# Slot feed-forward of a vision tower: slots in pairs on 64-column tiles, with row and column tiles for dispatch and mixing

## What was changed

- Slots go through the loop in 32 pairs. For fc1 and fc2 the even slot's matmul writes partitions 0 to 63 and the odd slot's 64 to 127, alternating; Gelu, transposes and copies then act on 128 partitions. The loop is written out, and fc1 reads `yT` itself, without GpSimd's copy.
- Weights are loaded a pair at a time into five buffers of each kind (ten slots). The outputs are stored as pairs and read back in five parts, the first 32 of the image axis on partitions 0 to 63 and the other 32 on 64 to 127.
- Dispatch: contraction over 32 tokens (two images) on four row tiles. Mixing: contraction over 128 (64 slots, two images), 32 tokens as columns, on four column tiles; its bias matmuls come first.
- The prologue scales the tokens ahead of the logits, computes logits transposed, and shares copies and sums between VectorE and ScalarE. The small inputs are loaded in the Mamba stage. In `position`, `encoder`, `experts` nothing changes.

```diff
 SLOTS, F = 64, 768
 FC = F // P
-WR = 4
+NPAIR = SLOTS // 2
+PAIRS_IN = 5
+Y_BUFS = 3
+HTILES = HT
+CHUNKS = (8, 16, 24, 29, NPAIR)
...
-        w1 = [sb(f"ffn_w1_{i}", [HD2 + 1, 2, F]) for i in range(WR)]
-        w2 = [sb(f"ffn_w2_{i}", [P, FC, D]) for i in range(WR)]
+        w1 = [sb(f"ffn_w1_{i}", [HD2 + 1, 2, 2, F]) for i in range(PAIRS_IN)]
+        w2 = [sb(f"ffn_w2_{i}", [P, 2, FC, D]) for i in range(PAIRS_IN)]
...
         @block.sync
+            def load_w1(p):
+                c = p % PAIRS_IN
+                need(sp, fc1_done, p - PAIRS_IN + 1)
+                src = a["ffn_w1"][2 * p:2 * p + 2, :, :].rearrange("s (p k) f -> p s (k f)", k=2)
+                sp.dma_start(w1[c][0:HD2, :, :, :].rearrange("p s k f -> p s (k f)"), src).then_inc(w1_in[c], 16)
+                sp.dma_start(w1[c][HD2:HD2 + 1, :, 0, :], a["ffn_b1"][2 * p:2 * p + 2, :].unsqueeze(0)).then_inc(w1_in[c], 16)
+
+            def load_w2(p):
+                c = p % PAIRS_IN
+                need(sp, fc2_done, p - PAIRS_IN + 1)
+                src = a["ffn_w2"][2 * p:2 * p + 2, :, :].rearrange("s (p c) d -> p s (c d)", c=FC)
+                sp.dma_start(w2[c][:, :, :, :].rearrange("p s c d -> p s (c d)"), src).then_inc(w2_in[c], 16)
+
+            def store(p):
+                sp.wait_ge(y2_ready, p + 1)
+                sp.dma_start(y_dram[2 * p:2 * p + 2, :, :].rearrange("s b d -> (s b) d"), y2[p % Y_BUFS][:, :]).then_inc(y_out[p % Y_BUFS], 16)
+
+            def collect(lo, hi):
+                for c in range(Y_BUFS):
+                    sp.wait_ge(y_out[c], 16 * len(range(c, hi, Y_BUFS)))
+                for par in range(2):
+                    rows = slice(par * SLOTS + 2 * lo, par * SLOTS + 2 * hi)
+                    sp.dma_start(y2s[rows, :, :], y_dram[2 * lo:2 * hi, par * HIMG:(par + 1) * HIMG, :]).then_inc(y_in, 16)
...
         @block.tensor
+            for q in range(4):
...
+                for m in range(2):
+                    for t in range(2):
+                        for r in range(4):
+                            rows = slice(r * 32, (r + 1) * 32)
+                            at = (2 * m + t) * P
+                            mm = nc.tensor.matmul(rounds[q % 2][r][0:HD2, at:at + P], xn[rows, 2 * q + t, m:D:2],
+                                                  disp2[rows, 2 * q + t, :, :].rearrange("p a s -> p (a s)"), start=True, stop=True)
+                mm.then_inc(y_full, 1)
...
+            def fc1(p):
+                j, c = p % 2, p % PAIRS_IN
+                need(pe, gelu_done, p - 1)
+                pe.wait_ge(w1_in[c], 32 * (p // PAIRS_IN + 1))
+                for lo, hi in ((0, 512), (512, F)):
+                    for k, rows in ((0, HD2 + 1), (1, HD2)):
+                        for s in range(2):
+                            mm = nc.tensor.matmul(big[j][s * IMG:(s + 1) * IMG, lo:hi], yT[0:rows, k, 2 * p + s, :], w1[c][0:rows, s, k, lo:hi],
+                                                  start=(k == 0), stop=(k == 1))
+                mm.then_inc(fc1_done, 1)
+
+            def turn(p):
+                j = p % 2
+                pe.wait_ge(gelu_done, p + 1)
+                for k in range(FC):
+                    if k % 3 == 0:
+                        need(pe, gT_ready, 2 * (p - 1) + k // 3 + 1)
+                    at = k // 3 * 512 + k % 3 * P
+                    mm = nc.tensor.transpose(mid[:, at:at + P], g[j][:, k:F:FC], kept.ident[:, :])
+                    if k % 3 == 2:
+                        mm.then_inc(t_done, 1)
+
+            def fc2(p):
+                j, c = p % 2, p % PAIRS_IN
+                need(pe, y2_ready, p - 1)
+                pe.wait_ge(w2_in[c], 16 * (p // PAIRS_IN + 1))
+                for k in range(FC):
+                    if k % 3 == 0:
+                        pe.wait_ge(gT_ready, 2 * p + k // 3 + 1)
+                    for s in range(2):
+                        at = slice(s * IMG, (s + 1) * IMG)
+                        mm = nc.tensor.matmul(low[j][at, 0:D], gT[j][:, k, at], w2[c][:, s, k, :], start=(k == 0), stop=(k == FC - 1))
+                mm.then_inc(fc2_done, 1)
...
+            def combined(t, src, first):
+                for b in range(4):
+                    n = 4 * t + b
+                    at = slice(b * 32, (b + 1) * 32)
+                    mm = nc.tensor.matmul(outs[t][at, 0:D], comb_bd[:, n * 32:(n + 1) * 32], src(n), start=first, stop=not first)
+                return mm
 
             for t in range(NT):
...
+                combined(t, lambda n: kept.b2[:, :], True)
+            pe.wait_ge(y_in, 32 * len(CHUNKS))
             for t in range(NT):
...
+                combined(t, lambda n: y2s[:, n, :], False).then_inc(out_full, 1)
```

More of the change, by code:

```diff
@@ L951, in slot_experts @@
[L951 to L955, removed]
-        bn = sb("ffn_bn", [P, NT, 8])
+        g = [sb(f"ffn_g{i}", [P, F]) for i in range(2)]
+        gT = [sb(f"ffn_gT{i}", [P, FC, P]) for i in range(2)]
+        y2 = [sb(f"ffn_y2_{i}", [P, D]) for i in range(Y_BUFS)]
@@ new lines, in slot_experts @@
+        bn = sb("ffn_bn", [P, NT, 8])
+        work = y2s[:, :, :].rearrange("p b d -> p (b d)")
+        xnT = work[0:HD2, 0:2 * TOK].rearrange("p (k n) -> p k n", k=2)
+        disp = work[0:SLOTS, 2 * TOK:3 * TOK].rearrange("p (b t) -> p b t", t=SEQ)
+        lts = work[0:SLOTS, 3 * TOK:4 * TOK]
+        disp2 = work[:, 4 * TOK:5 * TOK].rearrange("p (t a s) -> p t a s", a=2, s=SLOTS)
+        xn, tok, sqr = kept.r, kept.n, kept.n
+        spare = kept.n[:, :, :].rearrange("p t d -> p (t d)")
@@ L957, in slot_experts @@
+        comb = spare[:, 0:NT * SLOTS].rearrange("p (t s) -> p t s", s=SLOTS)
+        comb2 = spare[:, NT * SLOTS:3 * NT * SLOTS].rearrange("p (t a s) -> p t a s", a=2, s=SLOTS)
+        comb_bd = kept.r[:, :, :].rearrange("p t d -> p (t d)")[:, 0:TOK]
         big = [bank(f"ffn_big{i}", (P, 1024)) for i in range(2)]
-        mid = [bank(f"ffn_mid{i}") for i in range(2)]
+        mid = bank("ffn_mid", (P, 1024))
         low = [bank(f"ffn_low{i}") for i in range(2)]
-        w1_in = [sem(f"ffn_w1_in{i}") for i in range(WR)]
@@ L975, in slot_experts @@
-        LOOPS = SLOTS // WR - 1
+        rounds = ((mid[:, 0:512], mid[:, 512:1024], low[0][:, :], low[1][:, :]),
+                  (big[0][:, 0:512], big[0][:, 512:1024], big[1][:, 0:512], big[1][:, 512:1024]))
+        outs = (mid[:, 0:512], mid[:, 512:1024], big[1][:, 0:512], big[1][:, 512:1024],
+                big[0][:, 0:512], big[0][:, 512:1024], low[0][:, :], low[1][:, :])
+        w1_in = [sem(f"ffn_w1_in{i}") for i in range(PAIRS_IN)]
+        w2_in = [sem(f"ffn_w2_in{i}") for i in range(PAIRS_IN)]
@@ new lines, in slot_experts @@
+        y_out = [sem(f"ffn_y_out{i}") for i in range(Y_BUFS)]
+        y_in = sem("ffn_y_in")
+        y_dram = nc.dram_tensor("ffn_y_scratch", [SLOTS, IMG, D], F32, kind="Internal").ap()
+        half_set, ones_set, pow_asked, pow_done, dve_steps = (sem(f"ffn_{n}") for n in ("half_set", "ones_set", "pow_asked", "pow_done", "dve_steps"))
+        slots_ready, slT_full, slT_ready, xn_ready, sums_ready = (sem(f"ffn_{n}") for n in ("slots_ready", "slT_full", "slT_ready", "xn_ready", "sums_ready"))
@@ L977, in _ @@
         @block.sync
         def _(sp):
[L979 to L1004, removed]
@@ new lines, in collect @@
+            def collect(lo, hi):
[4 more added lines that the diff above has]
+                    sp.dma_start(y2s[rows, :, :], y_dram[2 * lo:2 * hi, par * HIMG:(par + 1) * HIMG, :]).then_inc(y_in, 16)
+            for p in range(PAIRS_IN):
+                load_w1(p)
+                load_w2(p)
+            for p in range(NPAIR + 2):
+                if p + PAIRS_IN < NPAIR:
+                    load_w1(p + PAIRS_IN)
+                if p >= 2:
+                    if p - 2 + PAIRS_IN < NPAIR:
+                        load_w2(p - 2 + PAIRS_IN)
+                    store(p - 2)
+                    for lo, hi in zip((0,) + CHUNKS, CHUNKS):
+                        if p == min(hi + 3, NPAIR + 1):
+                            collect(lo, hi)
@@ L1010, in _ @@
         @block.gpsimd
         def _(pool):
[L1012 to L1019, removed]
-                pool.wait_ge(pow_asked, k + 1)
[L1021 to L1035, removed]
@@ new lines, in _, with power @@
+            nc.gpsimd.memset(half[:, :], -0.5).then_inc(half_set, 1)
+            pool.wait_ge(half_set, 1)
+            def power(k, t, n):
+                pool.wait_ge(pow_asked, k + 1)
+                need(pool, pow_done, k)
+                nc.gpsimd.tensor_tensor(t, t, half[0:n, 0:1].broadcast_to([n, t.shape[1]]), ALU.pow).then_inc(pow_done, 1)
+            power(0, st[:, 0, :], P)
+            power(1, sst[:, 0:1], SLOTS)
+            power(2, st[:, 1, :], P)
+            pool.wait_ge(pow_done, 3)
@@ L1037, in _ @@
+            nc.gpsimd.memset(yT[HD2:HD2 + 1, 0, :, :], 1.0).then_inc(ones_set, 1)
+            pool.wait_ge(ones_set, 1)
+            for h in range(2):
```

(165 more changed lines are left out.)

228 lines of the change are left out of this document (53 added, 175 removed).

## What the kernel has to compute

```python
xn = _rms_norm(x, norm_weight, RMS_EPS)
tok = _l2_normalize(xn)
sl = _l2_normalize(slots) * scale[:, None]
logits = jnp.einsum('sd,btd->bst', sl, tok)
dispatch_w = jax.nn.softmax(logits, axis=-1)
combine_w = jax.nn.softmax(logits, axis=-2)
y = jnp.einsum('btd,bst->bsd', xn, dispatch_w)
y = jnp.einsum('sio,bsi->bso', fc1_weight, y) + fc1_bias
y = jax.nn.gelu(y, approximate=False)
y = jnp.einsum('sio,bsi->bso', fc2_weight, y) + fc2_bias
out = jnp.einsum('bsd,bst->btd', y, combine_w)
```

## Where the time went without the edit

| | before |
|---|---|
| median of 3 runs | 2585.2 us (2584.1 to 2591.39) |
| profiled execution: time / span | 2587.61 us / 2585.1 us |
| mean granted TensorE clock | 0.891 |
| busy over the span: PE, PEld, DVE, ACT, POOL | 83%, 52%, 60%, 34%, 23% |
| instructions | 36975 |
| DMA over the span | 164.49 MB, mean 64 GB/s |

### Profiler output for the unedited kernel

The page is one execution under the profiler, slowest core; times in us unless marked ns, Lnnn a source line. Parts: engine busy times, 40 slices in busy tenths (PEclk is TensorE's granted clock), DMA queues, the critical chain, the costliest instruction groups (busy, mean ns, idle before and its releaser), DMA issues. The chain is left out here.

```text
span 2585.1 us, 36975 instructions
## 1 busy us (share of the span) xinstructions
PE 2133.9 (83%) x13796; PEld 1346.3 (52%) x13796; DVE 1547.8 (60%) x2763; ACT 871.8 (34%) x1342; POOL 605.0 (23%) x520
## 2 busy tenths in 40 slices
PE   5866767675648999998758999999999999995596
PEld 5732222222224666667436666666666566663375
DVE  3757989989943111111137777877777777874332
ACT  3023535353403111110014545545454545451011
POOL 0005444445420000000011322323132322323101
PEclk9967878887868999995779999999999999997698
DMA  6010000000032777762130101110011101100584
GB/s 173 1 27 0 1 0 0 0 0 0 1 77 71 222 216 222 216 197 51 39 75 2 38 2 38 38 38 25 14 38 38 38 2 38 38 2 15 158 254 139
DMA packets 56954, 164.49 MB, mean 64 GB/s; under 512 B 13431, under 2 KB 30059, under 8 KB 56075
## 3 DMA queue, kind: packets, MB, share of 16 engines
q1 hardware_dynamic: 56042, 160.97, 22.3%
q0 software_dynamic: 768, 1.57, 0.2%
HBM read 153.27 MB, written 9.24 MB: 63 GB/s over the span
## 5 line engine op out<-in xcount | busy, mean ns | idle before, releaser
L1702 PE MATMUL enc_g<-s_enc_h1T,s_enc_w 96*128 96x512 f32 x576 | 262.4, 606 | 15.6 <-ACT s_enc_h1T L1532 15.6
L511 POOL TENSOR_TENSOR s_mam_dbu<-s_mam_dtu,s_mam_b 128x1536 f32<-128x1536 f32 x64 | 221.3, 3461 | 190.3 <-ACT s_mam_b L559 110.0
L812 DVE TENSOR_TENSOR_SCAN s_mam_state<-mam_da,s_mam_dbu 128x512 f32<-128x512 f32 x192 | 220.6, 1204 | 46.5 <-ACT mam_da L599 23.7
L1489 POOL TENSOR_TENSOR s_enc_var<-s_enc_var,s_enc_neg_half 128x2 f32<-128x2 f32 x96 | 67.1, 699 | 743.8 <-DVE s_enc_var L1826 743.8
L701 PE MATMUL mam_y<-s_mam_hc,s_kept_ident 128*128 128x512 f32 x384 | 222.3, 726 | 0.7 <-DVE s_mam_hc L818 0.7
L599 ACT ACTIVATE mam_da<-s_mam_dt,s_mam_decay 128x480 f32<-128x480 f32 x192 | 124.0, 660 | 251.1 <-DVE s_mam_state L812 244.4
L1712 PE MATMUL enc_g<-s_enc_w,s_enc_gT 128*128 128x192 f32 x1152 | 199.6, 330 | 0.9 <-ACT s_enc_gT L1570 0.9
L1778 DVE TENSOR_SCALAR s_enc_kbd<-s_enc_kT,s_kept_head_rows 96x512 f32<-96x512 f32 x192 | 187.2, 1042 | 18.6 <-ACT s_enc_kT L1540 18.6
L1638 PE MATMUL enc_g<-s_enc_hT,s_enc_w_qkv 96*96 96x512 f32 x384 | 172.7, 603 | 20.4 <-ACT s_enc_hT L1532 14.4
L1712 PEld LDWEIGHTS enc_g<-s_enc_w,s_enc_gT 128*128 128x128 f32 x1152 | 185.9, 190 | 6.0 <-issue 1.7
L1702 PEld LDWEIGHTS enc_g<-s_enc_h1T,s_enc_w 96*128 96x128 f32 x576 | 106.8, 192 | 146.5 <-issue 146.5
(11 more groups left out here) (310 smaller groups left out, 3880.7 us busy)
## 6 DMA issues: line engine op xcount, KB each, us to landing
s_ffn_w<-ffn_w SPq DMA_DIRECT2D x128, 576.0 KB, 3.9
s_enc_w<-enc_w SPq DMA_DIRECT2D x24, 576.0 KB, 8.4
s_moe_wi<-moe_wi SPq DMA_DIRECT2D x23, 576.0 KB, 5.5
s_moe_wo<-moe_wo SPq DMA_DIRECT2D x23, 576.0 KB, 5.4
s_tok_x<-x_grid SPq DMA_DIRECT2D x6, 1296.0 KB, 12.7
s_enc_rows<-enc_rows SPq DMA_DIRECT2D x12, 576.0 KB, 6.7
s_enc_w_qkv<-enc_w_qkv SPq DMA_DIRECT2D x12, 432.0 KB, 3.6
ffn_y_scratch<-s_ffn_y SPq DMA_DIRECT2D x64, 48.0 KB, 3.5
```

Of the source, the lines that this page charges most:

```text
L511: nc.gpsimd.tensor_tensor(dbu[s % 2][:, :, :], dtu[n % 2][:, :, :], b_sb[s % 2][:, :].unsqueeze(1).broadcast_to([P, CI, HTOK]), ALU.mult). ...
L812: nc.vector.tensor_tensor_scan(state[s % 2][:, c, :], da_bank[q % 2][:, :], dbu[s % 2][:, c, :], 0.0, ALU.mult, ALU.add).then_inc(scanned, 1)
L1702: mm = nc.tensor.matmul(ring.bank(use)[:, :], w_1[f // 2 % 2][:, j, m * P:(m + 1) * P], h1T[:, j, :], start=(j == 0), stop=(j == 1))
```

## Forecast, written ahead of the run

Weight traffic was to bound the changed loop: 312 us from 747 to near 1059, then 33 us of tail, ending the stage near 1092 instead of 1235, 143 us less: 2442 us, predicted as 2440, range 2395 to 2485.

## Timing with the edit

Run time went down by 4.8%.

| | before | after |
|---|---|---|
| median | 2585.19 us (2584.1 to 2591.39, 4 runs) | 2458.57 us (2453.55 to 2478.76, 4 runs) |
| profiled execution: time / span | 2587.61 / 2585.1 us | 2478.76 / 2477.0 us |
| mean granted TensorE clock | 0.891 | 0.876 |

The ratio is 0.9517, with a 95% interval from 0.9469 to 0.9565: 4.8% faster, about 125 us.

What follows compares the result with a forecast made beforehand.

Steps and rivals of the forecast that it cites:

- The loop was bound by TensorE: In the feed-forward loop before the change: TensorE busy throughout at full clock, about 5.6 us a slot, 360 us for 64.
- Tiles on the two column halves overlap: In the changed loop: a pair of slots costs about 5.7 us instead of 11.3, so 32 pairs take 185 us.
- Then the weights set the pace: In the changed loop: 81 MB at 260 GB/s take 312 us, from 747 us to last weights near 1059.
- The shorter prologue: Ahead of the loop: some 20 us shorter, hidden under the weight traffic, with ten slots of buffers keeping the queue full.
- Last pairs, read-back, mixing and normalising: Behind the last weights: these together take 33 us, so the stage ends near 1092 instead of 1235 us.
- The strongest way to a slower kernel: In the loop: 64-column tiles don't overlap, waits drop the clock to 0.8; loop 450 us, kernel about 2615; slower 0.03.

## Afterwards

### Why the prediction was right, and which term of it was mis-sized

The main cause of the outcome: the change halves TensorE's time for a pair of slots, from 11.26 to 5.69 us, so that the feed-forward loop goes from being set by TensorE to being set by the transfer of its 75.5 MB of weights, and it stops there. In the two traces the stage became 104 us shorter: 45 in the loop, 38 behind it (fewer mixing matmuls on column tiles, most of the outputs read back early) and 21 in the prologue; these three are read from the traces, and none of them was run alone. With three quarters of the weights of all but the first five pairs left out, the changed kernel takes 2351.6 us instead of 2458.6; with twice the output buffers it takes 2463.8, the same.

- *Forecast 2440 us (2395 to 2485), measured 2458.6.* The direction, the new bottleneck and the range held; the time came out 19 us above the forecast.
- *The loop was bound by TensorE, 5.6 us a slot.* Right: it took 362.4 us for 64 slots.
- *Tiles on the two column halves overlap; a pair costs 5.7 us.* Right: 5.69 us wherever weights were there, and in the kernel with a quarter of the weights for the whole loop (185.3 us for 32 pairs).
- *Then the weights set the pace: 81 MB at 260 GB/s from 747 us, the last landing near 1059.* Right in kind, and this is the term that was mis-sized. In the profiled execution the last weights landed at 1094.4 us, 230 GB/s from the first load at 741.9: 352 us instead of 312. That execution was 20 us above the median; if those 20 us belong here, the median stands for 332 us and 244 GB/s, an estimate, and the 20 us over 312 are the forecast's miss. The 260 lay above both stretches of the kernel before that it was read from, 241 GB/s at full share and 254 at a share of 0.89; with these the transfer would have been put at 319 to 336 us. And the changed kernel reads its outputs back in five parts, four during the loop, which the forecast had counted only as bytes, 3.1 of 81 MB. With one read-back after the loop the median is 2432.3 us, 26 less. In the changed kernel's trace the rate goes from 252 to 216 GB/s at the first read-back and stays between 188 and 240, where the other's has 283 to 298; the first is the slowest execution of its kernel and the second the fastest of its own.
- *The shorter prologue, about 20 us, is hidden under the traffic.* Right on its length (21 us), wrong on hiding it. Ten slots of buffers, 11.8 MB, were full after about 43 us (742 to 785), and the prologue now takes 42.4: the queue stays full only because the prologue is shorter. At 784 to 788 us the DMA share is 0.22: the queue had nothing left to do. A prologue of the old length would have left it idle that much longer; this was read from the trace and not run. The other side was run: with buffers for four slots the kernel takes 2493.4 us, 35 more, since the queue idles through most of the prologue.
- *Last pairs, read-back, mixing and normalising take 33 us after the last weights.* Right: 33.5 us (1094.4 to 1127.9). After the last output copy it is 27.2 us instead of 65.1. Mixing against the read-back data now takes 5 us of TensorE, 1115.4 to 1120.2, where it began at 1181.9 and had its last sum read at 1228.5 before.
- *The strongest way to a slower kernel: no overlap, and the clock at 0.8.* The matmuls did overlap, and the clock did fall, to between 0.74 and 0.83, once TensorE waited for weights. It cost nothing that can be seen: at 0.75 a pair would take about 7.6 us (5.69/0.75), and from 850 us on its output copies mostly came 10 to 16 us apart. And with all of one slot's matmuls ahead of the other's a pair takes 8.22 us, not 11.3: that kernel measured 2460.4 us.

So of the 104 us that the stage lost in the two traces, 59 came from the prologue and the tail and 45 from the loop, where TensorE's own time fell by 177 us (362.4 to 185.3). The rest of the loop's gain was turned into waiting for memory. The overlap of the two column halves, the most visible part of the change, is worth nothing here beyond what slot-after-slot order in pairs already gives: 2458.6 against 2460.4 us.

Left open: how read-backs in the loop cost more than their bytes. With them the 4608-byte packets took 320 ns in the changed kernel's trace, and 222 ns with one read-back after the loop. But with the same read-backs they took 302 ns with at most four large loads under way, 261 ns with ten and all of one slot's matmuls ahead of the other's, and 214 ns where the queue ran empty in between (share 0.85). So neither the read-backs alone nor the depth of the queue explains them.

### What to carry to other kernels

When a change halves the time of the engine that sets a loop, divide the loop's bytes by the rate of a saturated stretch first, and by no higher one: where that quotient is longer than the engine's new time, it is the forecast, and what lies before and behind the loop may be worth as much. A wait on a buffer's store under a full queue says little about the buffer; double the buffers once and see whether the time moves. Small extra transfers woven into a saturated stream are to be timed and not counted as bytes: here reading back in parts saved 4.5 us behind the loop in the traces and cost 26 us in all. And before two traces are compared, see where each execution stands among the times of its kernel: here two that were 66 us apart stood for medians 26 us apart.

### What the runs showed of the hardware

- Matmuls on the two 64-column halves overlap even where they are not alternated: with all of one slot's matmuls ahead of the other's, those of the next half start while the last ones of this half still run, and a pair took 8.22 us against 5.69 alternated and 11.26 as two slots one by one.
- A saturated stream of the same weight loads moved 283 to 298 GB/s in 30-us windows of one kernel and 188 to 240 in another at the same DMA share of 1.02. Full share says that the queues are busy, not how much they carry. The Trainium skill, page "DMA: Bandwidth & Descriptors", section "Where 436 GB/s comes from", gives about 358 GB/s as the limit of one core's share of the memory, which binds transfers between memory and the on-chip buffer. By that, as an estimate, 81.1 MB would take about 227 us; the changed kernel's trace had 352 us, and the measurement decides. Nor is the figure a ceiling here: with one read-back after the loop, 413 GB/s were moved from 1020 to 1026 us, while the loop's last weights and stores came.
- A lower clock went unnoticed: it was 0.74 to 0.83 from 850 us on in the changed kernel's loop (full is 2.4 GHz, the other level 1.2) and 1.00 from 790 to 970 us with all of one slot's matmuls ahead of the other's, and both kernels took the same time (2458.6 and 2460.4 us).
